# A vision layer on one core: one inverse for all heads on VectorE, outputs with features on partitions, 8 of 20 convolutions on GpSimd

## The chip, the core and the metric

The kernel runs on one core of a Trainium2 chip. The metric is the device time of one execution in microseconds. Two runs of the kernel before gave 195.85 and 196.03 us, median 195.94 us. A difference of about 2% is what a measurement of this kernel tells from none.

## What is computed

A layer of a vision transformer over 16 images of 37 tokens (36 patches and a class token), 256 features:

```
x  = concat(class_token, patches @ W_lin.T + b) + positions
q, k = l2norm(silu(conv4(x @ Wq))), l2norm(silu(conv4(x @ Wk)))   # 8 heads of 128, causal, 4 taps
v  = silu(conv4(x @ Wv))                                          # 8 heads of 64
beta  = 2 * sigmoid(x @ Wb)
alpha = exp(-exp(A_log) * softplus(x @ Wa + dt_bias))
# over the 37 tokens, per image and head:
state = alpha * (state - beta * (state @ k) k^T) + beta * v k^T;  o = state @ q
y  = (o * rsqrt(mean(o*o) + 1e-5) * silu(x @ Wg)) @ Wo
h  = layernorm(x + y);  out = layernorm(h + int8_linear(h))
```

Both kernels replace the walk over tokens by algebra: with K the decayed and scaled products of keys of one image and head (37 x 37, strictly triangular), the outputs are V^T (I + K)^-1 times the decayed query scores. There are 16 x 8 = 128 such problems.

## The kernel before

The engines' programs are written out by hand, each a list of calls of small functions, with semaphores between them (`wait_ge`, `then_inc`). SP issues the loads in one row: patches, then weights by pairs of heads.

TensorE multiplies the patches (L1239), VectorE adds positions (L687), and then the attention goes by 4 pairs of heads. Each pair has 5 chunks of 128 features (k, q, k, q, v). For a chunk TensorE projects (`project`, L1258), ScalarE copies to SBUF with padding (`copy_xp`, L429) and makes the first tap (`tap0`, L438), VectorE adds the other three (`tap`, L698), and ScalarE applies SiLU (L454). 20 chunks make 60 steps on VectorE.

For each head of a pair: alpha is spread over partitions by a matmul and multiplied up by a scan (L740); scores are made by 16 small matmuls per half, 8 images side by side and 2 on top of each other at partitions 0 and 64 (L1315), and decayed on VectorE (L750). The inverse has two levels. Blocks of 10 tokens are gathered (L1348), scaled, spread, replicated to all rows by matmuls (L1332), and inverted on VectorE by 9 products and 9 differences (`sub_product` L817, `sub_difference` L822). Then TensorE makes two products (`z_product`, `p_product`) and three rounds (`inverse_round`, L1383), each followed by a subtraction on VectorE (`w_round`, L863). The lengths of queries are column sums by matmuls of one column (L1324).

Outputs have tokens on partitions (`output`, L1394). They are squared (L478) and copied (L484) by ScalarE and summed by VectorE (L871); GpSimd takes the power -0.5 (`o_scale`, L356) and multiplies (`o_normed`, L364); TensorE transposes them (`o_trans`), and VectorE multiplies the gate (`gated`, L881). GpSimd also takes the power 0.5 of the keys' squared lengths (`k_norm`, L350). The output projection adds the residual in PSUM (`first_out` to `last_out`, L1416 to L1426). Layer norms, the int8 matmul and the stores end the kernel.

## Time and profile before

| what | value |
|---|---|
| median of two runs | 195.94 us |
| the profiled execution | 195.85 us |
| its span in the profile | 194.1 us |
| TensorE, VectorE, ScalarE, GpSimd busy | 168.1, 139.4, 76.4, 48.4 us |
| instructions of TensorE, VectorE, ScalarE, GpSimd | 2688, 344, 148, 54 |
| mean granted clock of TensorE | 0.909 of full |

The profile is of one execution. Its engines are PE (TensorE), PEld (its weight loads), DVE (VectorE), ACT (ScalarE), POOL (GpSimd) and SP. The span goes from the first to the last record; 1.75 us of the execution's time lie around it. A busy time is the sum of an engine's instructions, and says nothing about which engine was waited for; that stands in the chain of waits and in the idle times.

### The profile page before, as it was taken

How to read it: one execution, taken by the hardware profiler on the slowest of the kernel's cores; microseconds unless marked ns; L12 is line 12 of the kernel's file. 1: busy time of each engine (PE TensorE's matmuls, PEld its weight loads, DVE VectorE, ACT ScalarE, POOL GpSimd, SP SyncE). 2: the span in 40 equal slices, each digit the busy share in tenths (PEclk: the TensorE clock that was granted, in tenths of full speed). 3: DMA queues.
4: the chain of work that ended last, by engine and by line, in shares of the span. 5: the costliest groups of instructions: out<-in, count | busy, mean ns of one | idle time of the engine just before them, and what ended most of it. 6: DMA issues, size and time to landing. Idle time of an engine off the chain costs nothing.

```text
span 194.1 us, 6426 instructions
## 1 busy us (share of the span) xinstructions
PE 168.1 (87%) x2688; PEld 124.0 (64%) x2688; DVE 139.4 (72%) x344; ACT 76.4 (39%) x148; POOL 48.4 (25%) x54
## 2 busy tenths in 40 slices
PE   7999993399999799999999999999988999990520
PEld 3777671267757578668789647779767888880310
DVE  0111039988999999999999638999889695138592
ACT  2002693566737473266932021591024204005702
POOL 8100000000600006000500003800771374707251
PEclk9999998559999999999999558999999999999555
DMA  5999930000000000000000000000000000000003
GB/s 129 303 309 298 380 101 0 0 0 3 2 5 0 3 0 3 3 3 3 2 3 3 3 0 3 3 5 5 3 3 0 7 3 3 2 2 0 0 0 125
DMA packets 7027, 8.37 MB, mean 43 GB/s; under 512 B 1439, under 2 KB 5487, under 8 KB 6999
## 3 DMA queue, kind: packets, MB, share of 16 engines
q1 hardware_dynamic: 6373, 7.87, 13.0%
q8 instruction: 21, 0.34, 0.8%
q10 hardware_dynamic: 626, 0.10, 0.3%
q14 instruction: 7, 0.06, 0.1%
HBM read 7.36 MB, written 0.61 MB: 41 GB/s over the span
## 4 chain that ended last, share of the span: by engine, by line
PE 61%; DVE 12%; SPq 9%; issue 8%; DMA 4%; POOL 3%; DVEq 0%; POOLq 0%; ACT 0%; ACTq 0%
PE PA L1258 18%; PE PR L1332 4%; PE PY L1383 4%; PE PS L1383 4%; DMA onw_sb<-onw 4%; DVE conv L698 4%; PE PR L1324 3%; PE PS L1315 3%; PE PY L1315 3%; PE PR L1348 3%; PE PR L1416 2%; PE PA L1340 2%; POOL x_sb L399 2%; DVE tri L822 2%; PE PY L1358 2%
## 5 line engine op out<-in xcount | busy, mean ns | idle before, releaser
L698 DVE SCALAR_TENSOR_TENSOR conv<-xp,tap_sb,conv 128x592 f32<-128x592 f32 x60 | 48.9, 828 | 0.4
L429 ACT ACTIVATE xp<-PA 128x296 f32<-128x296 f32 x40 | 16.7, 420 | 47.9 <-PE PA L1258 45.6
L350 POOL TENSOR_TENSOR kn<-n,half_c 104x16 f32<-104x16 f32 x4 | 12.5, 3135 | 74.5 <-DVE n L766 74.5
L356 POOL TENSOR_TENSOR onrm<-omean,mhalf_c 104x8 f32<-104x8 f32 x8 | 13.1, 1636 | 52.1 <-DVE omean L874 48.1
L1258 PE MATMUL PA<-hT,wq_sb 128*128 128x296 f32 x64 | 19.3, 428 | 2.1 <-ACT xp L429 2.1
L1258 PE MATMUL PA<-hT,wk_sb 128*128 128x296 f32 x64 | 19.8, 444 | 0.0
L438 ACT ACTIVATE conv<-xp,tap_sb 128x592 f32<-128x592 f32 x20 | 15.4, 782 | 0.2
L1258 PEld LDWEIGHTS PA<-hT,wq_sb 128*128 128x128 f32 x64 | 11.4, 189 | 6.5 <-issue 3.4
L1258 PEld LDWEIGHTS PA<-hT,wk_sb 128*128 128x128 f32 x64 | 12.0, 198 | 4.8 <-issue 1.7
L817 DVE TENSOR_TENSOR tmp<-PR,tri 104x144 f32<-104x144 f32 (+8 forms) x36 | 8.6, 239 | 4.2 <-PE PR L1332 2.5
L454 ACT ACTIVATE KQ<-conv 128x592 f32<-128x592 f32 x16 | 11.0, 705 | 1.5 <-DVE conv L698 1.4
L1258 PE MATMUL PA<-hT,wv_sb 128*128 128x296 f32 x32 | 11.4, 490 | 0.0
L822 DVE TENSOR_TENSOR tri<-tri,tmp 104x144 f32<-104x144 f32 (+8 forms) x36 | 9.8, 271 | 0.6
L364 POOL TENSOR_TENSOR ogn<-osb,onrm 104x512 f32<-104x512 f32 x8 | 9.2, 1172 | 1.5 <-PE PA L1402 1.3
L1266 PE MATMUL PA<-hT,wg_sb 128*128 128x296 f32 x32 | 9.3, 423 | 0.0
L1332 PE MATMUL PR<-spr,cst 40*40 40x488 f32 x32 | 9.0, 686 | 0.0
L1258 PEld LDWEIGHTS PA<-hT,wv_sb 128*128 128x128 f32 x32 | 6.7, 223 | 3.5 <-issue 2.2
L464 ACT ACTIVATE gateT<-PA 128x296 f32<-128x296 f32 x8 | 3.3, 416 | 13.9 <-PE PA L1266 13.9
L863 DVE TENSOR_TENSOR W<-Pm,PY 104x320 f32<-104x320 f32 x12 | 5.8, 482 | 3.4 <-PE PY L1383 3.3
L1239 PE MATMUL PA<-x_sb,wlin_sb 128*128 128x288 f32 x24 | 8.1, 423 | 0.0
L863 DVE TENSOR_TENSOR W<-Pm,PS 104x320 f32<-104x320 f32 x12 | 5.8, 483 | 3.1 <-PE PS L1383 3.1
L889 DVE TENSOR_SCALAR wo_sb<-wo_sb,onw_sb 128x1024 f32<-128x1024 f32 x1 | 0.8, 754 | 10.0 <-DMA onw_sb<-onw 10.0
(174 smaller groups left out, 335.2 us busy)
## 6 DMA issues: line engine op xcount, KB each, us to landing
x_sb<-xT SPq DMA_DIRECT2D x12, 144.0 KB, 3.4
wk_sb<-wk SPq DMA_DIRECT2D x4, 256.0 KB, 7.1
wq_sb<-wq SPq DMA_DIRECT2D x4, 256.0 KB, 7.2
wlin_sb<-wlin SPq DMA_DIRECT2D x6, 128.0 KB, 3.4
wv_sb<-wv SPq DMA_DIRECT2D x4, 128.0 KB, 7.1
wg_sb<-wg SPq DMA_DIRECT2D x4, 128.0 KB, 7.0
wo_sb<-wo SPq DMA_DIRECT2D x1, 512.0 KB, 6.8
out_rows<-res SPq DMA_DIRECT2D x1, 384.0 KB, 2.6
```

The lines of the kernel that those rows point to most:

```text
L350: gp.tensor_tensor(kn[v % 2][:, :], n2[:, :], half_c[:, :], ALU.pow).then_inc(kn_made, 1)
L356: gp.tensor_tensor(onrm[h][:, :], omean[h][:, :], mhalf_c[0:ROWS, :], ALU.pow).then_inc(onrm_made[h], 1)
L429: act.activation(dst[:, half * HSEQ:(half + 1) * HSEQ, 0:T], PA[:, half, 0:HTOK].rearrange("p (n t) -> p n t", t=T), ACT.Copy).then_inc(xp ...
L438: act.activation(conv[c][:, :].rearrange("p (n t) -> p n t", t=T), xp[c][:, 0:NSEQ * TP].rearrange("p (n t) -> p n t", t=TP)[:, :, 0:T], A ...
L454: act.activation(dst, src, ACT.Silu).then_inc(silu_done[c], 1)
L698: dve.scalar_tensor_tensor(y_c, xp[c][:, j:j + NSEQ * TP].rearrange("p (n t) -> p n t", t=TP)[:, :, 0:T], tap_sb[:, i:i + 1], y_c, ALU.mul ...
L822: dve.tensor_tensor(tri[:, :, :, 0:m], tri[:, :, :, 0:m], tmp[:, :, :, 0:m], ALU.subtract).then_inc(tri_step, 1)
L863: dve.tensor_tensor(W[h][:, :, :], Pm[h][:, :, :], HOME[h][0:ROWS, 0, 0:NCP * TP].rearrange("p (n t) -> p n t", t=TP), ALU.subtract).then_ ...
L1258: mm = pe.matmul(PA[:, half, 0:HTOK], wt[:, w, k, h * KD:(h + 1) * KD], hT[:, k, half * HTOK:(half + 1) * HTOK], start=(k == 0), stop=(k = ...
L1315: mm = pe.matmul(SC[h][s * SEAT:s * SEAT + TP, n, 0:2 * TP], KQ[h][:, 2 * n + s, 0, :], KQ[h][:, 2 * n + s, :, :].rearrange("p x t -> p (x ...
L1332: mm = pe.matmul(PR[r, h, 0:NCP * NR], cst[r, C_MD:C_MD + TP], spr[h][r, :, :].rearrange("p n r -> p (n r)"), start=True, stop=True)
L1383: mm = pe.matmul(HOME[h][r, 0, n * TP:(n + 1) * TP], Zm[h][r, n, :], moving[r, n, :], start=True, stop=True)
```

## The change

Nearly all of the attention is written anew; patches, layer norms, the int8 part and stores keep their code, on other buffers.

- **One inverse.** Keys' chunks come first. The key products of a pair are copied to SBUF and sent by DMA through memory so that each of the 128 problems has a partition of its own (`store_keys`, `load_keys`). The gates go to the same layout straight from SBUF to SBUF, and one scan of 1600 elements makes all decays. When all pairs are there, VectorE inverts all 128 problems at once, in 36 steps of a product and a subtraction. The inverse goes back through memory: rows 0 to 27 early, 28 to 36 (and padding) at the end.
- **Features on partitions.** Outputs are V^T times a product of inverse and decayed scores, with two heads of 64 features on the partitions, so that no transposition of outputs is needed. Squares are summed over features by a matmul with a block matrix of 1/64 (`o_squares`); queries' squares by a matmul with a matrix of 1e-5 (`query_squares`). The root is ScalarE's: Ln, then Exp with scale -0.5.
- **GpSimd** makes 8 of the 20 convolutions (`BY_POOL`), each of 7 instructions: a multiply for tap 0, and for each other tap a multiply into `prod` and an addition.
- The weight scaling and conversions of VectorE stand behind 24 convolution steps; the gates' matmuls (Wa, Wb) are 4 wide products.

The core of the diff (new functions, and what stood in their place):

```diff
-    sub_product / sub_difference (9 each per pair, blocks of 10), expand, z_masked_out, w_round (3 per head)
+            def inverse_product(m):
+                r, c = T - 1 - m, m + 1
...
+                dve.tensor_tensor(upd[:, 0:r * c].rearrange("p (r c) -> p r c", c=c),
+                                  KKp[:, m, m + 1:T].unsqueeze(2).broadcast_to([P, r, c]),
+                                  Xp[:, m:m + 1, 0:c].broadcast_to([P, r, c]), ALU.mult).then_inc(inv_step, 1)
+            def inverse_update(m):
+                r, c = T - 1 - m, m + 1
+                dve.wait_ge(inv_step, 2 * m + 1)
+                dve.tensor_tensor(Xp[:, m + 1:T, 0:c], Xp[:, m + 1:T, 0:c],
+                                  upd[:, 0:r * c].rearrange("p (r c) -> p r c", c=c), ALU.subtract).then_inc(inv_step, 1)
+BY_POOL = (2, 5, 9, 11, 13, 15, 17, 19)
+            def scaled_tap(i, j):
...
+                gp.tensor_scalar(prod[:, :].rearrange("p (n t) -> p n t", t=T), seats(xp[b][:, j:j + NSEQ * TP])[:, :, 0:T],
+                                 tap_sb[:, i * KS + j:i * KS + j + 1], None, ALU.mult).then_inc(prod_made, 1)
+            def added_tap(i, j):
...
+                gp.tensor_tensor(conv[b][:, :], conv[b][:, :], prod[:, :], ALU.add).then_inc(conv_tap[i], 1)
-                gp.tensor_tensor(onrm[h][:, :], omean[h][:, :], mhalf_c[0:ROWS, :], ALU.pow).then_inc(onrm_made[h], 1)
+            def rms_log(p, half):
+                act.wait_ge(sum_made, 2 * p + half + 1)
+                act.activation(rms[:, p % 2, toks(half)], rms[:, p % 2, toks(half)], ACT.Ln).then_inc(log_made, 1)
+            def rms_scale(p, half):
+                act.wait_ge(log_made, 2 * p + half + 1)
+                act.activation(rms[:, p % 2, toks(half)], rms[:, p % 2, toks(half)], ACT.Exp, scale=-0.5).then_inc(rms_made, 1)
+            act.preload_act_table_set("natural_log_exp_and_others")
+            sp.wait_ge(inv_step, 2 * XROWS - 2)
+            sp.dma_start(x_d[:, 0:XROWS, :], Xp[:, 0:XROWS, :]).then_inc(x_stored, 16)
...
+            sp.wait_ge(inv_step, 2 * T - 2)
+            sp.dma_start(x_d[:, XROWS:TP, :], Xp[:, XROWS:TP, :]).then_inc(x_stored, 16)
+            sp.wait_ge(x_stored, 16 * 2)
+            for g in range(2):
+                for s in range(2):
+                    m = slice(XSPLIT[g], XSPLIT[g + 1])
+                    sp.dma_start(XK[s * SEAT + XROWS:s * SEAT + TP, m, :],
+                                 x_d[s * SEAT:(s + 1) * SEAT, XROWS:TP, :][m].rearrange("m t c -> t m c")).then_inc(x_landed[g], 16)
```

`tap` on VectorE is as before and is called for the other 12 chunks.

The order of VectorE's instructions before, in the middle of the third pair of heads (`tmp` and `tri` are the triangular step, W and Pm the rounds, PR, PS and PY are PSUM):

```order
L817 TENSOR_TENSOR tmp<-PR,tri 104x16x9
L863 TENSOR_TENSOR W1<-Pm1,PY 104x320
L822 TENSOR_TENSOR tri<-tri,tmp 104x16x9
L698 SCALAR_TENSOR_TENSOR conv4<-xp4,tap_sb,conv4 128x592
L817 TENSOR_TENSOR tmp<-PR,tri 104x16x8
L863 TENSOR_TENSOR W1<-Pm1,PY 104x320
L822 TENSOR_TENSOR tri<-tri,tmp 104x16x8
L817 TENSOR_TENSOR tmp<-PR,tri 104x16x7
L698 SCALAR_TENSOR_TENSOR conv3<-xp3,tap_sb,conv3 128x592
```

And now, where the inverse starts (KKp the key products, Dp the decays, Xp the inverse, B4 a PSUM bank, decS the decays in score layout):

```order
L890 TENSOR_TENSOR KKp<-KKp,Dp 128x31x31
L896 TENSOR_TENSOR KKp<-KKp,cs 128x31x31
L926 TENSOR_TENSOR upd<-KKp,Xp 128x70
L933 TENSOR_TENSOR Xp<-Xp,upd 128x35x2
L926 TENSOR_TENSOR upd<-KKp,Xp 128x102
L933 TENSOR_TENSOR Xp<-Xp,upd 128x34x3
L926 TENSOR_TENSOR upd<-KKp,Xp 128x132
L933 TENSOR_TENSOR Xp<-Xp,upd 128x33x4
L926 TENSOR_TENSOR upd<-KKp,Xp 128x160
L868 SCALAR_TENSOR_TENSOR conv2<-xp2,tap_sb,conv2 128x592
L939 TENSOR_TENSOR x_sb<-B4,decS 104x320
L933 TENSOR_TENSOR Xp<-Xp,upd 128x32x5
```

Products and subtractions alternate in one chain, all with both inputs in SBUF (KKp, Xp, upd), with convolution steps between them, where before the products read PSUM and rounds stood between.

GpSimd before, in the first half of the attention:

```order
L350 TENSOR_TENSOR kn0<-n2,half_c 104x16
L350 TENSOR_TENSOR kn1<-n2,half_c 104x16
L356 TENSOR_TENSOR onrm1<-omean1,mhalf_c 104x8
L364 TENSOR_TENSOR ogn<-osb1,onrm1 104x8x64
L356 TENSOR_TENSOR onrm0<-omean0,mhalf_c 104x8
L364 TENSOR_TENSOR ogn<-osb0,onrm0 104x8x64
L350 TENSOR_TENSOR kn0<-n2,half_c 104x16
L350 TENSOR_TENSOR kn1<-n2,half_c 104x16
```

And now, from its first convolution to the start of the second:

```order
L412 TENSOR_SCALAR prod<-xp2,tap_sb 128x592
L421 TENSOR_TENSOR conv2<-conv2,prod 128x592
L412 TENSOR_SCALAR prod<-xp2,tap_sb 128x592
L421 TENSOR_TENSOR conv2<-conv2,prod 128x592
L412 TENSOR_SCALAR prod<-xp2,tap_sb 128x592
L421 TENSOR_TENSOR conv2<-conv2,prod 128x592
L404 TENSOR_SCALAR conv0<-xp0,tap_sb 128x592
L412 TENSOR_SCALAR prod<-xp0,tap_sb 128x592
L421 TENSOR_TENSOR conv0<-conv0,prod 128x592
```

The few powers and multiplies by head have given way to convolutions one behind the other.

ScalarE in the last part of the attention before (osq and osb are the squares and the copies of outputs):

```order
L471 ACTIVATE Pm1<-PY 104x320
L471 ACTIVATE Pm0<-PS 104x320
L464 ACTIVATE gateT<-PA 128x296
L478 ACTIVATE osq0<-PS 104x512
L484 ACTIVATE osb0<-PS 104x512
L478 ACTIVATE osq1<-PY 104x512
L484 ACTIVATE osb1<-PY 104x512
L464 ACTIVATE gateT<-PA 128x296
```

And now, for the last three halves (L618 is Ln, L622 is Exp):

```order
L618 ACT_TABLE_LOAD
L618 ACTIVATE rms<-rms 128x296
L622 ACT_TABLE_LOAD
L622 ACTIVATE rms<-rms 128x296
L618 ACT_TABLE_LOAD
L618 ACTIVATE rms<-rms 128x296
L622 ACT_TABLE_LOAD
L622 ACTIVATE rms<-rms 128x296
L618 ACT_TABLE_LOAD
L618 ACTIVATE rms<-rms 128x296
L622 ACT_TABLE_LOAD
L622 ACTIVATE rms<-rms 128x296
```

A table load stands ahead of each root instruction; from the first square of outputs to the last root there are 16 of them.

## Rows read from the trace of the kernel before

**Rows 1.** The page, busy time of each engine.

```profile
PE 168.1 (87%) x2688; PEld 124.0 (64%) x2688; DVE 139.4 (72%) x344; ACT 76.4 (39%) x148; POOL 48.4 (25%) x54
```

**Rows 2.** Windows by stage: us, then busy of each engine, granted clock, DMA share.

```profile
57.00:149.00 92.00, 89.08 (x1817) 67.18 (x1816) 82.66 (x208) 37.95 (x75) 20.67 (x11) 0.94 0.01 3
149.00:175.00 26.00, 25.48 (x480) 21.55 (x478) 14.16 (x32) 5.33 (x11) 10.74 (x8) 1.00 0.01 3
175.00:194.10 19.10, 3.91 (x20) 2.15 (x20) 12.20 (x47) 7.64 (x18) 8.64 (x12) 0.61 0.10 32
```

**Rows 3.** The chain that ended last, shares by engine (the page).

```profile
PE 61%; DVE 12%; SPq 9%; issue 8%; DMA 4%; POOL 3%; DVEq 0%; POOLq 0%; ACT 0%; ACTq 0%
```

**Rows 4.** Timeline of ScalarE and VectorE around the first convolution steps.

```profile
19.23 0.79 ACT L438 ACTIVATE conv<-xp,tap_sb 128x592 f32<-128x592 f32 x1
27.33 0.75 DVE L889 TENSOR_SCALAR wo_sb<-wo_sb,onw_sb 128x1024 f32<-128x1024 f32 x1 [10.04 <-DMA onw_sb<-onw]
28.00 1.70 DVE L698 SCALAR_TENSOR_TENSOR conv<-xp,tap_sb,conv 128x592 f32<-128x592 f32 x2
```

**Rows 5.** The page: GB/s in 40 slices; queues (packets, MB, share); issues (us to landing).

```profile
GB/s 129 303 309 298 380 101 0 0 0 3 2 5 0 3 0 3 3 3 3 2 3 3 3 0 3 3 5 5 3 3 0 7 3 3 2 2 0 0 0 125
...
q10 hardware_dynamic: 626, 0.10, 0.3%
...
out_rows<-res SPq DMA_DIRECT2D x1, 80.0 KB, 2.2
```

**Rows 6.** Groups by shape: line, engine, out<-in, count | busy us, mean ns | idle before.

```profile
L698 DVE SCALAR_TENSOR_TENSOR conv<-xp,tap_sb,conv 128x592 f32<-128x592 f32 x60 | 48.9, 828 | 0.4
...
L822 DVE TENSOR_TENSOR tri<-tri,tmp 104x144 f32<-104x144 f32 x4 | 1.2, 305 | 0.1
...
L822 DVE TENSOR_TENSOR tri<-tri,tmp 104x16 f32<-104x16 f32 x4 | 0.7, 180 | 0.0
...
L740 DVE TENSOR_TENSOR_SCAN dec<-PR,cst 104x320 f32<-104x320 f32 x8 | 6.4, 812 | 0.0
...
L399 POOL TENSOR_TENSOR x_sb<-x_sb,fv_sb 128x256 f32<-128x256 f32 x4 | 2.8, 722 | 0.0
...
L329 POOL MEMSET xp<- 128x643 f32 x5 | 2.9, 633 | 0.3 <-POOLq L1689 0.3
...
L350 POOL TENSOR_TENSOR kn<-n,half_c 104x16 f32<-104x16 f32 x4 | 12.5, 3135 | 74.5 <-DVE n L766 74.5
...
L356 POOL TENSOR_TENSOR onrm<-omean,mhalf_c 104x8 f32<-104x8 f32 x8 | 13.1, 1636 | 52.1 <-DVE omean L874 48.1 <-PE PA L1402 4.0
...
L429 ACT ACTIVATE xp<-PA 128x296 f32<-128x296 f32 x40 | 16.7, 420 | 47.9 <-PE PA L1258 45.6 <-DVE conv L698 2.2
```

**Rows 7.** Timeline of VectorE and GpSimd where both work.

```profile
121.02 0.83 DVE L698 SCALAR_TENSOR_TENSOR conv<-xp,tap_sb,conv 128x592 f32<-128x592 f32 x1
121.10 1.64 POOL L364 TENSOR_TENSOR ogn<-osb,onrm 104x512 f32<-104x512 f32 x1
...
144.32 2.04 POOL L364 TENSOR_TENSOR ogn<-osb,onrm 104x512 f32<-104x512 f32 x2 [1.34 <-PE PA L1402]
144.41 1.05 DVE L822 TENSOR_TENSOR tri<-tri,tmp 104x80 f32<-104x80 f32 x1
145.38 0.47 DVE L863 TENSOR_TENSOR W<-Pm,PS 104x320 f32<-104x320 f32 x1
```

**Rows 8.** Groups by line: ScalarE's table loads in the gates.

```profile
L494 ACT ACT_TABLE_LOAD x1 | 1.3, 1283 | 0.0
L498 ACT ACT_TABLE_LOAD x1 | 1.3, 1283 | 0.0
```

**Rows 9.** The chain in order of time: start, us, 32 small matmuls each.

```profile
108.47 1.22 PE PS L1383 x32
...
118.39 0.74 PE PS L1383 x32
```

**Rows 10.** Timeline of TensorE, the last output projection.

```profile
174.34 0.59 PE L1426 MATMUL PS<-wo_sb,OT 128*80 128x256 f32 x2
```

More of the change, by code:

```diff
@@ new lines, in gates, with side @@
+            def gates(p, half):
+                pe.wait_ge(wg_loaded, 16)
+                j = half + 2 * (p % 2)
+                take(j, gate_silu, 2 * p + half + 1)
+                for k in range(DC):
+                    mm = pe.matmul(B[j][:, 0:HTOK], wg_sb[:, p, k, :], hT[:, k, half * HTOK:(half + 1) * HTOK],
+                                   start=(k == 0), stop=(k == DC - 1))
+                mm.then_inc(gate_done, 1)
+            def side(g):
+                return slice(g * SEAT, g * SEAT + TP)
@@ new lines, in output @@
+            def output(p, half):
+                pe.wait_ge(m_copied, 2 * p + half + 1)
+                pe.wait_ge(r_made, 2 * p + half + 1)
+                take(2 + half, og_made, 2 * p + half + 1)
+                for n in range(HSEQ):
+                    for g in range(2):
+                        at = half * HSEQ + n
+                        mm = pe.matmul(PO[half][g * VD:(g + 1) * VD, n * T:(n + 1) * T], R[side(g), p, at, :],
+                                       Ms[side(g), (p % 2) * NSEQ + at, 0:T], start=True, stop=True)
+                mm.then_inc(o_done, 1)
@@ new lines, in _ @@
+            project(11, 0)
+            project(11, 1)
+            project(12, 0)
+            query_scores(0, 0)
+            query_squares(0, 0)
+            query_scores(0, 1)
+            query_squares(0, 1)
+            project(12, 1)
+            v_trans(0, 0)
+            v_trans(0, 1)
+            gates(1, 0)
+            gates(1, 1)
+            gates(2, 0)
+            gates(2, 1)
+            gates(3, 0)
+            gates(3, 1)
+            project(13, 0)
+            project(13, 1)
```

2097 lines of the change are left out of this document (948 added, 1149 removed).

## The prediction

> **What bounds the kernel now.** I read the page's busy times first, then a table of windows by stage, the chain of waits, the groups of instructions by shape, and last the timeline where VectorE and GpSimd work together. The page shows TensorE busy for 87% of the span, VectorE for 72%, ScalarE for 39%, GpSimd for 25% [rows 1]. The windows show why: from 57 to 149 us TensorE is busy for 89.1 of 92 us and VectorE for 82.7, with 1817 matmul instructions against 208 on VectorE [rows 2]. The chain passes between both, TensorE 61% [rows 3]. So the middle costs 92 us because a chain of small matmuls and a chain of VectorE edits alternate. The last 19 us (layer norms, FFN) are the same code in both kernels. The profiled execution took 195.85 us for a span of 194.1 us, so 1.75 us lie around the span; the median of the runs shown is 195.94 us. All sums below are made against the 195.85 us.
>
> **The change, stage by stage.** I follow the time through five stages.
>
> *Start.* Before, the first convolution step on VectorE starts at 28.0 us although its input was written at 19.2 to 20.0 us, because a weight scaling queued ahead waits for the last load until 27.3 us [rows 4]. The change moves it behind 24 convolution steps. The new early wait is that of softplus on the four small SBUF to SBUF transfers of the gates, which SP issues behind all weights: 12 pieces of 147, 6 of 131, 8 of 262 and 2 of 524 KB make 5.8 MB, and at the pace of the loads before (5.0 MB in four slices of 4.85 us, then 380 GB/s [rows 5]) they are through at about 22 us, so with a landing of some 2 us VectorE gets on at about 24 us.
>
> *Convolutions up to the inverse.* One step on VectorE takes 0.81 us (828 ns, starts a little closer) [rows 6]. Ahead of the inverse stand 24, of which two are done by 24 us: 22 x 0.81 = 17.8 us. The scan over 1600 elements is not in the trace; at the row's 812 ns for 320 it is between 1.7 us (1600 x 0.97 + 165 ns, a tensor_tensor) and 4.1 us (5 x 812 ns). I take 3.4, near to the scan's own row. Small pieces (gates, weights) add 3 us. That ends at 48 us; the keys of the last pair need SiLU, scores, copy, a store and a load (2.2 us each to land by the row of the small stores [rows 5], plus issue), so without GpSimd's interference the inverse starts at 52 us.
>
> *Interference.* GpSimd now makes 8 convolutions of 7 instructions each, one behind the other. The timeline shows what it does to VectorE: a VectorE subtraction with both inputs in SBUF, 0.24 us long by its size (165 ns and 0.97 ns for each of 80 elements, worked out below), took 1.05 us when it met a GpSimd multiply at 144.4 us, and ended 0.12 us after it; at 121.1 us it was the other way round, GpSimd's multiply took 1.64 instead of 1.02 us behind a convolution step; an instruction with an input in PSUM passes unharmed [rows 7]. So the two exclude each other, and every convolution step and every instruction of the new inverse has two SBUF inputs. At 144.4 us VectorE lost 1.05 - 0.24 = 0.81 of GpSimd's 1.02 us; with 0.06 us for the next VectorE instruction to be there, a GpSimd instruction of length d costs VectorE d - 0.27 us. For d: a multiply of 128x256 takes 0.72, of 104x512 with one repeated input 1.02 undisturbed (half of 2.04 [rows 7]; the former [rows 6]); 128x592 with two inputs lies between 1.12 and 1.66 us, and I take 1.42. The one-input multiply is in no row: at least a memset (633 ns for 643 elements, so 0.55), at most the two-input price, 1.42 us. I take 0.70, near the memset. A convolution is then 4 x 0.70 + 3 x 1.42 = 7.1 us, the mean instruction 1.01 us, and costs VectorE 0.74 us. Before the inverse 21 such instructions run, of which 5 fall where VectorE waits for the last copies: 16 x 0.74 = 12 us. The inverse starts at about 65 us.
> The Trainium skill ("SBUF — State Buffer", Who interferes with whom) says that the pair of ports is held for the whole instruction. The trace agrees that one blocks the other, but not for all 1.02 us: VectorE lost 0.81 us. By the rule's 1.01 us for each of 51 instructions the total would be 14 us more.
>
> *The inverse.* 72 dependent instructions, a product and a subtraction of (36 - m)(m + 1) elements for m = 0 to 35, 8436 in all. The rows of the old triangular step give 180 ns for 16 and 305 ns for 144 elements, so 165 ns + 0.97 ns each, and 0.04 us to the next [rows 6]. That is 72 x 0.205 + 2 x 8436 x 0.00097 = 14.8 + 16.4 = 31.2 us. Between them stand 12 convolution steps (10 us), the key scalings (2 x 222, 2 x 961 and some short ones, 4.5 us) and 6 decayed scores at 0.47, like the PSUM one in [rows 7] (2.8 us): 48.6 us. GpSimd's power of 37 elements takes some 6 us (3.1 for 16, 1.6 for 8 [rows 6]) and doesn't block; then the other 35 instructions fall all into the chain: 35 x 0.74 = 26 us. The inverse ends at 65 + 49 + 26 = 140 us. TensorE, which bound this stretch, is not late here: its inverse rounds, gathers and replications are gone.
>
> *Way out.* The rows of the inverse go to memory and back: issue, store, two loads, 5.5 us. Then products, outputs, squares, and a root by Ln and Exp. The build shows 16 table loads between the 16 root instructions, one ahead of each, and no load in the attention's last part before. One load takes 1283 ns, and before there was one each time the function went from Exp to Ln and back to Exp [rows 8]. ScalarE's work is 8 copies at 0.43, 8 squares and 16 root steps at 0.42 [rows 6], 16 loads at 1.28: 3.5 + 10.1 + 20.5 = 34.1 us. First matmuls after a pause run at the lower clock; the same 32 took 1.22 and 0.74 us [rows 9]: 6 us from landing to the first square. ScalarE is then without a break until the last root but for some 1.5 us, and 4 of its copies (1.8 us) lie in the 6 us: 5.5 + 6 + (34.1 - 1.8) + 1.5 = 45 us, and a multiply and the last three output products, 2 us. The output sums are complete at 140 + 47 = 187 us. Before, 26 us lay between the inverse's last triangle and this point (149 to 175 [rows 2, 10]).
> The Trainium skill ("ScalarE: Activation LUTs", Table sets: the hidden batching unit) says that Ln followed by Exp needs one load, as one set has both. By that rule 15 of the loads go and the sum is 19 us less. The trace of before shows a load at that very step, from Exp to Ln, and the build of the change has them in its last part (in its gates, behind the load written by hand, it has none); so the rule gets a small chance below.
>
> *End.* From there to the end of the span before: 194.1 - 174.9 = 19.2 us [rows 10], unchanged.
> Sum: 187 + 19.2 = 206.2 us span, + 1.75 = 208 us. I round down to 206, since some of the loads will lie beside waits (one at least, ahead of the first root).
>
> **Rivals.**
> (a) GpSimd runs beside VectorE at no cost. Then 12 + 26 = 38 us go: 168 us. For it: the power instructions in the trace block nothing. Against it: the places in [rows 7], all with inputs of some hundred elements. Faster.
> (b) The loads aren't paid: one set serves both functions, or ScalarE waits anyway where they stand. Minus 19: 187 us. For it: other waits in that phase, since outputs of late heads depend on earlier ones. Against: without loads I count 28 us for the phase, of them 14 ScalarE; with them ScalarE is the longest. This is the other side: faster as soon as more than 14 of the 20.5 us are hidden or absent, about 11 of the 16 loads, since 206 - 14 = 192.
> (c) GpSimd's one-input multiply is as slow as its two-input one, 1.42 us. Then 32 instructions cost 0.72 more, of which some 29 are felt: + 21 = 227 us.
> (d) The middle goes well on VectorE but the way to memory is slow: 5120 pieces of 160 bytes for the decay, 3584 and 1536 for the inverse. ScalarE's queue moved 626 packets of some 160 bytes in 0.3% of 16 engines' span, 15 ns each [rows 5]; so 1536 on 12 engines take 2 us, counted. At four times this price it is + 6 us, still slower.
>
> **How the numbers follow.** The forecast (both the exclusion and the loads are felt) has 0.65, with its own range of 192 to 220: the inverse's start and POOL's lengths are worth 10 us either way, the tail 4. (a) 0.09, (b) 0.14, (c) and (d) 0.12. A measurement of this kernel can tell about 2% from no change, so 192.0 and 199.9 us are the bounds. Faster: (a), most of (b), and 0.04 of the forecast: 0.24. Within 2%: 0.13 of the forecast and 0.02 of (b): 0.15. Slower: 0.61. Below 182 lie (a) and little of (b), above 222 most of (c): the range is 182 to 222.
>
> **What would show it.** In the profile after: VectorE's first convolution step at about 21 us; steps beside GpSimd at 1.3 to 1.9 us instead of 0.83 by their mean; the inverse's subtractions at 0.2 to 0.5 us where GpSimd is idle and near 1.2 where not; the first product at about 65 us, the last subtraction at about 140; in the last phase 16 loads of 1.28 us with ScalarE busy throughout, from there 19 us to the end. I am wrong if GpSimd's convolutions and undisturbed inverse instructions stand side by side, if its one-input multiply isn't near 0.70 us, or if between the last subtraction and the layer norm less than 35 us pass.

## The result and the profile after

The changed kernel takes 224.22 us (median of 11 runs, 223.78 to 229.12) against 195.94 us before. The ratio is 1.1475, with a 95% interval of 1.144 to 1.151: slower by 15%. The forecast was 206.0 us with a range of 182 to 222; the direction came, the size did not. Some runs of these kernels, of before as well, were disturbed (a lower TensorE clock, times some per cent longer); ratios leave them out, medians don't.

The page of the changed kernel: busy time, two of the rows in 40 slices, and the shares of the chain that ended last.

```profile
PE 149.1 (67%) x1664; PEld 109.5 (49%) x1664; DVE 131.4 (59%) x220; ACT 103.2 (46%) x188; POOL 124.8 (56%) x96
...
POOL 8300399998069999979999999970000000001751
PEclk9999999769599799999857585576998559696755
...
POOL 52%; PE 21%; ACT 14%; issue 7%; DVE 2%; DMA 2%; POOLq 1%; SPq 1%; DVEq 0%; ACTq 0%
POOL prod L412 21%; POOL conv L421 18%; POOL conv L404 7%; PE B L1229 5%; ACT L618 4%; PE B L1262 4%; ACT L622 3%; POOL kabs L425 3%; PE B L1312 2%; PE B L1335 2%; PE B L1324 2%; PE B L1360 2%; ACT rms L622 2%; ACT rms L618 2%; DMA wlin_sb<-wlin 2%
```

Before, the chain ran through TensorE for 61% [rows 3]. Now it runs through GpSimd for 52%, although GpSimd is busy for 56% of the span and TensorE for 67%. The slices show GpSimd at 9 in most slices up to two thirds of the span, and nothing of it behind that until the last tenth. The stages in windows (us; busy time and instructions of each engine; granted clock; DMA):

```profile
77.00:145.00 68.00, 44.06 (x496) 31.45 (x492) 62.80 (x90) 26.49 (x53) 63.66 (x34) 0.78 0.09 18
145.00:162.00 17.00, 11.12 (x309) 10.86 (x310) 4.93 (x9) 5.63 (x11) 4.31 (x3) 0.80 0.17 32
162.00:183.50 21.50, 18.71 (x314) 15.41 (x311) 5.13 (x12) 14.16 (x22) 0.00 (x0) 0.72 0.01 2
183.50:205.00 21.50, 14.98 (x102) 10.29 (x101) 6.31 (x17) 17.98 (x23) 0.00 (x0) 0.82 0.00 1
205.00:223.50 18.50, 4.24 (x21) 2.15 (x20) 11.54 (x47) 7.59 (x18) 8.70 (x12) 0.59 0.10 33
```

From 77 to 145 us VectorE is busy for 62.8 and GpSimd for 63.7 of 68 us: both are full. In [rows 2] that pair was TensorE and VectorE. GpSimd's groups by shape (count; busy us, mean ns of one; idle before); its power of 37 elements takes 6.3 us more:

```profile
L412 POOL TENSOR_SCALAR prod<-xp,tap_sb 128x592 f32<-128x592 f32 x24 | 47.6, 1982 | 1.6
L421 POOL TENSOR_TENSOR conv<-conv,prod 128x592 f32<-128x592 f32 x24 | 40.2, 1675 | 4.0 <-POOL prod L412 2.8
L404 POOL TENSOR_SCALAR conv<-xp,tap_sb 128x592 f32<-128x592 f32 x8 | 15.0, 1879 | 27.1 <-ACT xp L552 27.1
```

The one-input multiply takes 1982 ns by its mean. Of the groups' time a convolution takes 47.6 + 40.2 + 15.0 = 102.8 us over 8, or 12.9 us. Two places show who was waited for before the inverse (VectorE: start, length, idle before and its releaser):

```profile
67.51 3.56 DVE L868 SCALAR_TENSOR_TENSOR conv<-xp,tap_sb,conv 128x592 f32<-128x592 f32 x3 [6.26 <-ACT conv L561]
74.47 1.40 DVE L873 TENSOR_SCALAR n<-KKp 128x37 f32<-128x37 f32 x1 [3.41 <-DMA KKp<-kk_d]
...
77.36 0.20 DVE L926 TENSOR_TENSOR upd<-KKp,Xp 128x36 f32<-128x36 f32 x1
```

VectorE stood still for 6.26 us for ScalarE's first tap, which itself waits behind GpSimd in ScalarE's order, and then 3.41 us for the last keys. The first product is at 77.36. The end of the middle, all engines (start, length, engine, line, out<-in, idle before and its releaser):

```profile
148.10 1.48 POOL L421 TENSOR_TENSOR conv<-conv,prod 128x592 f32<-128x592 f32 x1 [0.17 <-POOL prod L412]
148.33 1.31 DVE L933 TENSOR_TENSOR Xp<-Xp,upd 128x36 f32<-128x36 f32 x1
...
149.62 0.71 ACT L577 ACTIVATE vT<-conv 128x592 f32<-128x592 f32 x1 [7.70 <-POOL conv L421]
...
150.86 5.51 PE L1312 MATMUL B<-ident,vT 64*40 64x64 f32 x128 [6.64 <-ACT Kt L592]
152.51 1.71 SPq L358 DMA_DIRECT2D XK<-x_d  x4
...
158.28 2.86 PE L1324 MATMUL B<-x_sb,XK 40*40 40x40 f32 x128
```

GpSimd's last addition (148.10 + 1.48) and VectorE's last update (148.33 + 1.31) end within 0.1 us of each other, at 149.6. ScalarE's SiLU of the last chunk has waited 7.7 us for GpSimd; TensorE's last transposes wait for ScalarE's copy right behind that SiLU (L592, 150.23); the products that need the inverse begin only behind them at 158.28, though the inverse's last loads were issued by 154.2. So part of the memory round trip is hidden behind GpSimd's last chunk. The beginning of the way out on ScalarE, and TensorE's last output products:

```profile
163.47 1.28 ACT L618 ACT_TABLE_LOAD   x1
164.77 0.45 ACT L618 ACTIVATE rms<-rms 128x296 f32<-128x296 f32 x1
165.24 1.28 ACT L622 ACT_TABLE_LOAD   x1
...
202.39 2.93 PE L1360 MATMUL B<-wo_sb,Kt 128*128 128x256 f32 x6 [2.39 <-DVE Kt L959]
```

Each root instruction of 0.45 us has a load of 1.28 us ahead of it, 16 in all, as the forecast counted them. The first LayerNorm deviation on GpSimd comes at 205.50 us, and the span ends at 223.5.

By the forecast's stages: the first product came at 77.4 us (forecast 65), the inverse took 72.2 us (75) and ended at 149.6 (140), from there to the last output product passed 55.7 us (47), and the end took 18.2 us (19.2). The sum of misses is 12.4 - 2.8 + 8.7 - 1.0 = 17.3 us, and with the 2 us that I rounded away 19.3, the distance from 206 to this execution's 225.28 us.

### The profile page after: what moved, and what is told of

It reads as the page before. It is cut to its first block, busy times and chain, and to the rows that moved or that the text cites. A ratio compares the mean times of both kernels' runs of the same rounds, so it can differ in the third digit from the quotient of the medians.

```text
span 223.5 us, 4236 instructions
## 1 busy us (share of the span) xinstructions
PE 149.1 (67%) x1664; PEld 109.5 (49%) x1664; DVE 131.4 (59%) x220; ACT 103.2 (46%) x188; POOL 124.8 (56%) x96
## 4 chain that ended last, share of the span: by engine, by line
POOL 52%; PE 21%; ACT 14%; issue 7%; DVE 2%; DMA 2%; POOLq 1%; SPq 1%; DVEq 0%; ACTq 0%
POOL prod L412 21%; POOL conv L421 18%; POOL conv L404 7%; PE B L1229 5%; ACT L618 4%; PE B L1262 4%; ACT L622 3%; POOL kabs L425 3%; PE B L1312 2%; PE B L1335 2%; PE B L1324 2%; PE B L1360 2%; ACT rms L622 2%; ACT rms L618 2%; DMA wlin_sb<-wlin 2%
## 5 line engine op out<-in xcount | busy, mean ns | idle before, releaser
L868 DVE SCALAR_TENSOR_TENSOR conv<-xp,tap_sb,conv 128x592 f32<-128x592 f32 x36 | 40.8, 1142 | 19.5 <-ACT conv L561 18.9
L412 POOL TENSOR_SCALAR prod<-xp,tap_sb 128x592 f32<-128x592 f32 x24 | 47.6, 1982 | 1.6
L421 POOL TENSOR_TENSOR conv<-conv,prod 128x592 f32<-128x592 f32 x24 | 40.2, 1675 | 4.0 <-POOL prod L412 2.8
L404 POOL TENSOR_SCALAR conv<-xp,tap_sb 128x592 f32<-128x592 f32 x8 | 15.0, 1879 | 27.1 <-ACT xp L552 27.1
L933 DVE TENSOR_TENSOR Xp<-Xp,upd 128x36 f32<-128x36 f32 (+17 forms) x36 | 28.5, 793 | 1.0
L1293 PE MATMUL B<-Qt,Kt 128*40 128x40 f32 x256 | 9.6, 265 | 19.2 <-ACT Qt L577 19.2
L926 DVE TENSOR_TENSOR upd<-KKp,Xp 128x36 f32<-128x36 f32 (+17 forms) x36 | 20.1, 558 | 3.5
L1262 PE MATMUL B<-hT,wq_sb 128*128 128x296 f32 x64 | 19.9, 460 | 1.6 <-ACT xp L552 1.6
L552 ACT ACTIVATE xp<-B 128x296 f32<-128x296 f32 x40 | 15.4, 414 | 8.4 <-PE B L1262 8.4
L1360 PE MATMUL B<-wo_sb,Kt 128*128 128x256 f32 (+1 forms) x40 | 14.5, 510 | 3.5 <-DVE Kt L959 3.5
L1262 PE MATMUL B<-hT,wk_sb 128*128 128x296 f32 x64 | 16.7, 417 | 0.0
L1262 PEld LDWEIGHTS B<-hT,wq_sb 128*128 128x128 f32 x64 | 13.1, 212 | 7.0 <-issue 4.0
L946 DVE TENSOR_TENSOR Kt<-B,gateT 128x296 f32<-128x296 f32 x8 | 3.5, 460 | 19.2 <-ACT osq L614 19.2
```

Source lines behind the costliest of these rows:

```text
L404: gp.tensor_scalar(conv[b][:, :].rearrange("p (n t) -> p n t", t=T), seats(xp[b][:, 0:NSEQ * TP])[:, :, 0:T], tap_sb[:, i * KS:i * KS + 1] ...
L412: gp.tensor_scalar(prod[:, :].rearrange("p (n t) -> p n t", t=T), seats(xp[b][:, j:j + NSEQ * TP])[:, :, 0:T], tap_sb[:, i * KS + j:i * KS ...
L421: gp.tensor_tensor(conv[b][:, :], conv[b][:, :], prod[:, :], ALU.add).then_inc(conv_tap[i], 1)
L552: act.activation(dst[:, half * HSEQ:(half + 1) * HSEQ, 0:T], B[(2 * i + half) % 4][:, 0:HTOK].rearrange("p (n t) -> p n t", t=T), ACT.Copy ...
L868: dve.scalar_tensor_tensor(y, seats(xp[b][:, j:j + NSEQ * TP])[:, :, 0:T], tap_sb[:, i * KS + j:i * KS + j + 1], y, ALU.mult, ALU.add).the ...
L926: dve.tensor_tensor(upd[:, 0:r * c].rearrange("p (r c) -> p r c", c=c), KKp[:, m, m + 1:T].unsqueeze(2).broadcast_to([P, r, c]), Xp[:, m:m ...
```

## The experiments

Two theories had to be told apart. *The hold*: VectorE can't work beside GpSimd, so its line gets longer (the forecast's). *The length*: GpSimd's own line is too long, and its results are waited for. A third question was what the table loads and the memory traffic cost.

**One table set for Ln and Exp.**

```diff
+            act.preload_act_table_set("natural_log_exp_and_others")
             rms_log(0, 0)
```

> Edit: one table set that holds both Ln and Exp is loaded by hand ahead of the first root, so that one load stands there in place of 16; nothing else changes. In the profile of the changed kernel 16 loads of 1283 ns stand between 163.5 and 201.3 us, 20.5 us. Loads are paid (forecast's term): 15 x 1.28 = 19.2 us less, 205 us. Loads partly hidden: ScalarE was idle for 1.15 + 0.63 + 3.43 + 1.29 = 6.5 us between 171 and 180 us, where it waits for TensorE, so 10 to 14 us less, 210 to 214 us. Loads hidden (rival b): no change, 224 us.

206.5 us (206.22 to 207.04), ratio to before 1.053 [1.049, 1.057]: 17.7 us less than the changed kernel. 15 loads are gone. From the first square to the first deviation pass 24.4 us in place of 43.4. The loads are paid, nearly in full.

**GpSimd's instructions short: both kinds, one kind, the other.** Each on one sequence of 16 (in the additions `[:, 0:T]`, in the multiplies `[:, 0:1, :]`), which leaves out 15 of 16 parts of that work; what is waited for stays.

> Leaves out: GpSimd's 8 convolutions work on one sequence of 16 only (128x37 in place of 128x592), same 56 instructions and waits. This takes away both GpSimd's own length and what it does to VectorE. GpSimd theory and port theory both: VectorE waits for nothing late before the inverse, the first inverse product comes at 50 to 58 us (77.4 in the changed kernel), the inverse takes the 48.6 us of the forecast's sum, and the end comes at 170 to 182 us. If neither counts and the chain of inverse instructions is by itself slower than its rows said, the inverse still takes 72 us and the end comes at 200 us or more.

> Leaves out: only GpSimd's one-input multiplies (32) work on one sequence; its 24 additions stay whole. GpSimd has 32 x 1.9 = 61 us less to do, and still holds VectorE up with its additions. Additions block, multiplies don't (what single rows of the changed kernel look like): VectorE loses up to 24 x 1.2 = 28 us against the kernel with both short, so the end comes 15 to 28 us later than there, 190 to 205 us. Both block alike, each by its length less 0.27 us (forecast's rule): 24 x 1.2 again, the same 190 to 205 us; the kernel with short additions tells these two apart.

> Leaves out: only GpSimd's 24 additions work on one sequence; its 32 one-input multiplies stay whole (1.76 us each, 56 us). Multiplies don't block VectorE: convolution steps stand at 0.83 us and small inverse instructions at 0.2 to 0.5 us beside them, and the end comes within 6 us of the kernel with both short, but for GpSimd's own length (8 x 7 = 56 us + 8 x 3 x 0.2 us, which fits before the inverse's end). Multiplies block by their length less 0.27 us: 32 x 1.49 = 48 us lost, of them some 40 felt, so the end comes 30 us or more later than with both short, over 205 us.

One execution each: 191.17, 213.34 and 202.61 us. None lies where it was expected: both short and short multiplies came later than said (170 to 182, 190 to 205), short additions between the two theories. VectorE's line in them, read from its groups and timeline:

| GpSimd's whole instructions | 36 conv steps, us | 72 of the inverse, us | first product | last update ends | time |
|---|---|---|---|---|---|
| none | 29.8 | 29.1 | 69.1 | 117.0 | 191.2 |
| multiplies | 34.0 | 34.1 | 73.0 | 128.3 | 202.6 |
| additions | 41.1 | 38.5 | 73.4 | 137.6 | 213.3 |
| both (changed kernel) | 40.8 | 48.6 | 77.4 | 149.6 | 224.2 |

Undisturbed, the 72 instructions took 29.1 us (forecast 31.2) and the inverse with all that stands in it 48.0 us (48.6). The hold is real, and falls on the additions above all: 24 of them added 11.3 + 9.4 = 20.7 us of VectorE time, 0.86 us each; 32 multiplies added 4.2 + 5.0 = 9.2, 0.29 us each. The expectation for the short additions said over 205 us if multiplies held VectorE by their length less 0.27 us; they don't. But the three kernels also shorten GpSimd's own line, so none of them takes the hold away and keeps the length. The other way round, the kernel with short multiplies says something. Its last addition and VectorE's last update:

```profile
117.39 1.50 POOL L423 TENSOR_TENSOR conv<-conv,prod 128x592 f32<-128x592 f32 x1 [0.17 <-POOL prod L414]
137.41 0.20 DVE L935 TENSOR_TENSOR Xp<-Xp,upd 128x36 f32<-128x36 f32 x1
```

GpSimd was done 18.7 us before the inverse, so its length didn't set the end, and still the kernel took 22 us more than with both short, 20.6 of them up to the last update: that is the hold of the 24 additions. A stretch of the changed kernel shows the difference between the two kinds:

```profile
86.12 1.67 POOL L421 TENSOR_TENSOR conv<-conv,prod 128x592 f32<-128x592 f32 x1
86.12 0.38 DVE L933 TENSOR_TENSOR Xp<-Xp,upd 128x210 f32<-128x210 f32 x1
86.60 1.45 DVE L926 TENSOR_TENSOR upd<-KKp,Xp 128x232 f32<-128x232 f32 x1
...
91.57 1.79 POOL L412 TENSOR_SCALAR prod<-xp,tap_sb 128x592 f32<-128x592 f32 x1
...
92.05 0.57 DVE L926 TENSOR_TENSOR upd<-KKp,Xp 128x252 f32<-128x252 f32 x1
...
93.18 0.44 DVE L926 TENSOR_TENSOR upd<-KKp,Xp 128x270 f32<-128x270 f32 x1
93.53 1.43 POOL L421 TENSOR_TENSOR conv<-conv,prod 128x592 f32<-128x592 f32 x1 [0.17 <-POOL prod L412]
93.66 1.61 DVE L933 TENSOR_TENSOR Xp<-Xp,upd 128x270 f32<-128x270 f32 x1
```

From 86.12 GpSimd adds, and VectorE's product, 0.38 us by its neighbour, takes 1.45. From 91.57 it multiplies with a scalar, and VectorE's products and updates pass in 0.42 to 0.57 us (two shown); by their size they take 0.41 and 0.43, so the first lost 0.16 us. At 93.53 it adds again, and an update takes 1.61.

**GpSimd's length without the hold, and the hold without the length.** Powers of a few elements take about as long as the multiplies and additions, and don't hold VectorE.

```diff
-                gp.tensor_tensor(conv[b][:, :], conv[b][:, :], prod[:, :], ALU.add).then_inc(conv_tap[i], 1)
+                gp.tensor_tensor(conv[b][:, 0:7], half_c[:, 0:7], half_c[:, 0:7], ALU.pow).then_inc(conv_tap[i], 1)
```

> Leaves out: each of GpSimd's 56 convolution instructions is a power of 9 elements (in place of a multiply) or 7 (in place of an addition), which by the rows of such powers takes 1.4 to 1.8 us, about as long, but doesn't hold VectorE up; all waits on GpSimd stay. So this keeps GpSimd's own length and takes only the exclusion away. Theory that the exclusion alone sets the middle: the inverse takes 48 us, ends at 117 to 125 us, and the kernel 191 to 197 us. Theory that GpSimd's own length is a second bound of its own: the inverse ends at 125 us or earlier all the same, but the last convolution ends at 138 to 148 us, its SiLU releases the last transposes only then, and the kernel takes 210 to 222 us.

222.58 and 222.68 us. Its groups on GpSimd and VectorE, and ScalarE's SiLU of the last chunk:

```profile
L413 POOL TENSOR_TENSOR prod<-half_c 128x9 f32<-128x9 f32 x24 | 45.5, 1896 | 1.3
L421 POOL TENSOR_TENSOR conv<-half_c 128x7 f32<-128x7 f32 x24 | 39.7, 1655 | 3.9 <-POOL prod L413 2.7
```

```profile
L868 DVE SCALAR_TENSOR_TENSOR conv<-xp,tap_sb,conv 128x592 f32<-128x592 f32 x36 | 29.6, 832 | 34.3 <-ACT conv L561 33.7
L933 DVE TENSOR_TENSOR Xp<-Xp,upd 128x36 f32<-128x36 f32 (+17 forms) x36 | 14.5, 404 | 1.1
L926 DVE TENSOR_TENSOR upd<-KKp,Xp 128x36 f32<-128x36 f32 (+17 forms) x36 | 14.5, 402 | 3.5
```

```profile
146.12 0.71 ACT L577 ACTIVATE vT<-conv 128x592 f32<-128x592 f32 x1 [8.17 <-POOL conv L421]
```

VectorE is undisturbed (832 and about 403 ns a piece), and its inverse ends at 136.8 us, some 13 us earlier than in the changed kernel. Yet the time falls by 1.6 us only: ScalarE waits 8.17 us for GpSimd's last convolution, and its SiLU starts at 146.1 in place of 149.6. With this length and no hold the kernel is nearly as slow as with both, so the length, with everything that waits in order behind it, is a cost of its own. But the length is not all GpSimd's. Undisturbed, the real instructions would take 32 x 1.76 + 24 x 1.43 = 90.6 us; in the changed kernel they take 102.8, as VectorE holds them up too, and the powers here take 99.7 (45.5 + 39.7, and 14.5 for the first taps). With the undisturbed length the kernel would take some 9 us less than 222.6, about 213 us: an estimate, since no run had that length without the hold. The counterpart:

```diff
+                    gp.tensor_scalar(prod[:, :], spare[:, :], tap_sb[:, j:j + 1], None, ALU.mult).then_inc(spare_made, 1)
...
+                        gp.tensor_tensor(spare[:, :], spare[:, :], prod[:, :], ALU.add).then_inc(spare_made, 1)
```

> Edit: all convolutions on VectorE (212.9 us), and GpSimd does 56 instructions of the old kinds and lengths on a buffer that nobody waits for. This keeps the exclusion and takes GpSimd's results off every path. By the runs with one kind short, the 24 additions held VectorE up by 16 us within the inverse and the 32 multiplies by 7; VectorE is now busier, so 24 to 38 us more than with all on VectorE alone, 237 to 251 us. If what slowed VectorE in the changed kernel was the waits for GpSimd's results, it stays at 213 us.

235.43 and 237.08 us, 23.3 us more than the kernel with all convolutions on VectorE (below), just under the 237 to 251 us that were expected if the hold is what counts.

```profile
L842 DVE SCALAR_TENSOR_TENSOR conv<-xp,tap_sb,conv 128x592 f32<-128x592 f32 x60 | 70.9, 1191 | 6.7 <-ACT conv L527 5.4
L900 DVE TENSOR_TENSOR upd<-KKp,Xp 128x36 f32<-128x36 f32 (+17 forms) x36 | 22.5, 624 | 3.0
L907 DVE TENSOR_TENSOR Xp<-Xp,upd 128x36 f32<-128x36 f32 (+17 forms) x36 | 19.5, 543 | 1.0
```

Undisturbed, 60 steps take 49.4 us and the 72 instructions 28.9 (the last version below); here 70.9 and 42.0, so VectorE lost 34.6 us. The hold, with nobody waiting for GpSimd's convolutions, costs 23 us by itself. That kernel's VectorE has 24 steps more to do than the changed one's, so the 23 us are not the hold's share there. What these runs and the end at 149.6 say together: GpSimd's length and the held VectorE run side by side and end together. Taking the hold away alone gained 1.6 us. Taking only GpSimd's length away, with exactly the full hold, was not run, but two kernels lie on both sides of it. With 20.7 us of hold (short multiplies) 213.3 us passed, and with 43.0 us (two-input multiplies, below) 231.0; in both GpSimd was done 19 to 21 us before VectorE. On the straight line between them the changed kernel's 30.5 us give 221 us, an estimate, so the hold alone would be nearly enough too. Not run either: fewer convolutions on GpSimd, and another order of ScalarE's instructions, so that less waits behind GpSimd's results.

**All 20 convolutions on VectorE.** The first taps of the 8 go to ScalarE, the 24 steps into VectorE's order in the order of chunks.

```diff
-BY_POOL = (2, 5, 9, 11, 13, 15, 17, 19)
+BY_POOL = ()
```

> Edit: GpSimd's 8 convolutions go to VectorE (24 more steps), their first tap to ScalarE (8 more instructions of 0.79 us); the results are the same. By the kernel with both of GpSimd's operations short (191.2 us, VectorE 36 steps): 9 of the steps stand before the inverse, where VectorE waited 14 us for keys but where 6 of them delay the keys themselves: + 5 us; 15 stand in the inverse, 15 x 0.81 = 12 us, and 3 steps of chunk 10 move there, 2.4 us: 191 + 5 + 14 = 210 us. Forecast's exclusion (mean 0.74 us for each of 56 GpSimd instructions, 38 us in all, against 20 us of added steps): 224 - 38 + 20 = 206 us. If GpSimd's help is worth its price: 224 us or more.

> Edit: all convolutions on VectorE as in the run before, and one table load in place of 16. The two gains lie one behind the other in the program, so they should add: 17.7 us less than with all convolutions on VectorE alone, 192 us. If the loads were only felt because something else was late, less than 12 us of it shows, 198 us or more.

212.9 us, ratio to before 1.083 [1.073, 1.093]: 11.3 us less than the changed kernel, with GpSimd's help taken away, and 3 to 7 us more than the two sums expected. And with one table set 202.0 us, ratio 1.030 [1.016, 1.044]: the gains add, but the second is 11 us, not 17.7. TensorE's granted clock goes with the difference. The first part of the way out in windows, first with one set and GpSimd's convolutions, then with one set and none:

```profile
162.00:174.00 12.00, 12.00 (x308) 10.06 (x305) 3.94 (x10) 6.89 (x15) 0.00 (x0) 1.00 0.02 4
```

```profile
145.40:162.00 16.60, 16.60 (x242) 13.07 (x241) 3.54 (x8) 6.36 (x13) 0.00 (x0) 0.50 0.01 2
```

In the first the granted clock is at 1.00 (the higher level, 2.4 GHz) and 12 us hold 308 matmuls; in the second it is at 0.50 (1.2 GHz) for 16.6 us that hold 242, and TensorE is busy throughout. There the loads would have been partly hidden. So the 17.7 us include what the higher clock gave once the loads were gone: in the changed kernel it was 0.50 from 174 to 183.5 us, with TensorE busy throughout. Why the chip granted the lower level there is open.

**The decay's load behind the keys**, in the changed kernel and in the one with all three edits.

```diff
-            load_decay()
             for p in range(2, NPAIR):
                 store_keys(p)
                 load_keys(p)
+            load_decay()
```

> Edit: SP issues the two loads of the decay (2 x 400 KB in 5120 pieces) behind the stores and loads of the last keys, not between those of the second and the third pair. In the profile of the changed kernel the third store of keys, issued at 59.3 us, is done only at 66.3 us, 7 us against 2.7 for the first, and the last keys' load starts at 70.6 although they were copied at 64.4. Theory that the decay's load delays the keys: the first inverse product comes 3 to 4 us earlier (77.4 to 74), the end 1 to 4 us earlier, 220 to 223 us (GpSimd's own last convolution, which ended at 149.6 together with the inverse, may hold it at 224 less the part that its power starts earlier). Theory that the keys wait for ScalarE and GpSimd alone: no change, 224 us.

> Edit: all convolutions on VectorE, one table load, and the decay's load behind the keys. VectorE waited 14.3 us for the last keys in the kernel with both operations short, most of it since the decay's pieces stood ahead of them; with 24 more steps part of this wait is work. Theory that the queue is what keeps the keys: 3 to 6 us less than the run before, 186 to 189 us. Otherwise the same, 192 us.

In the changed kernel: 225.14 us, the same. The first product came at 74.3, 3.1 us earlier as expected, and the inverse ended at 151.0, 1.3 later: the gain met VectorE's wait of 3.81 us for ScalarE's first tap of chunk 12, which stands in ScalarE's order behind the SiLU of chunk 9, GpSimd's:

```profile
84.34 0.83 DVE L868 SCALAR_TENSOR_TENSOR conv<-xp,tap_sb,conv 128x592 f32<-128x592 f32 x1 [3.81 <-ACT conv L561]
```

This already spoke for the length. With GpSimd out of the way the same edit gave 193.32 us (189.87 to 194.87) against 202.0, ratio to before 0.972 [0.952, 0.992] against 1.030 (186 to 189 us were expected), and the first product came at 63.3 in place of 69.3. SP's queue, changed kernel first, then this one (start of the issue, its length):

```profile
59.27 3.85 SPq L316 DMA_DIRECT2D kk_d<-XK  x1
66.29 0.86 SPq L321 DMA_DIRECT2D KKp<-kk_d  x2
```

```profile
49.75 0.49 SPq L316 DMA_DIRECT2D kk_d<-XK  x1
52.64 0.85 SPq L321 DMA_DIRECT2D KKp<-kk_d  x2
```

The third store was done at 66.3, when SP could go on, 7 us after its issue, behind the decay's 5120 pieces; without them ahead, at 52.6, 2.9 us after.

**More work where VectorE waits for keys** (chunks 10 and 11 ahead of the inverse), twice:

```diff
             tap(9, 3)
+            tap(10, 1)
...
+            tap(11, 3)
             key_squares()
```

> Edit: the kernel with all convolutions on VectorE, one table load and the decay last, and chunks 10 and 11 convolved ahead of the inverse instead of in it: 6 steps, 6 x 0.81 = 4.9 us, go into the 8.0 us that VectorE waits there for the last keys. Theory that VectorE's own line from the first product to the last update sets the end: 4 to 5 us less than that kernel, 186 us. If the way out or TensorE sets it, less than 2 us.

> The kernel with chunks 10 and 11 ahead of the inverse once more, since five of its six times of before lay 2 to 4% above the sixth, 181.9 us. Expected: the undisturbed times at 182 to 184 us, 7% under the kernel before (196 us).

187.96 us (181.88 to 189.46) and 186.86 us (184.48 to 188.83). The second has the ratio to before 0.9475 [0.937, 0.958]. It is the best version, 5% under the kernel before, though not the 7% that I expected.

**TensorE kept busy in its longest pause.**

```diff
+            for i in range(36):
+                pe.matmul(B[0][:, :], warm[:, 0:P], warm[:, :], start=True, stop=True)
             query_scores(3, 0)
```

> Edit: the kernel with all convolutions on VectorE, one table load and the decay last, plus 36 matmuls of zeros (128x512 bf16) that TensorE does in a pause of 12.3 us before the last query scores (109 to 122 us); their output is used by nothing. In that kernel the granted clock is 0.50 for the 17.4 us from the first square on, in which TensorE is busy throughout, and from square to statistics pass 34.5 us; in the kernel with one table load alone it was 1.00 there and 24.4 us pass. Theory that the way out there is bound by TensorE at the lower clock, after the pause: with the pause filled the clock is 1.00 in more of this stretch and 3 to 9 us go. Rival, that ScalarE's chain of Ln and Exp sets it: no change, and none if the clock stays low all the same.

193.82 us (189.19 to 196.03), ratio to before 0.968 [0.962, 0.973], against 0.972 without: no difference. The 36 matmuls filled 7.7 us of the pause and left 4.3, and in the profiled execution the granted clock of the 16.7 us from the first square on was 0.50 all the same. That execution was the longest of the seven, 196.03 us, and the clock of the shorter ones in this stretch isn't on record. So it stays open what the clock depends on there.

**GpSimd's multiply in two other forms**, in the changed kernel: neighbouring elements, and two inputs.

```diff
-                gp.tensor_scalar(prod[:, :].rearrange("p (n t) -> p n t", t=T), seats(xp[b][:, j:j + NSEQ * TP])[:, :, 0:T],
+                gp.tensor_scalar(prod[:, :], xp[b][:, j:j + NTOK],
```

> Leaves out: GpSimd's one-input multiplies read 592 neighbouring elements instead of 16 rows of 37 out of 40, so those convolutions are of shifted data; all else is the changed kernel. One of them took 1.76 us undisturbed, where GpSimd's two-input addition of as many neighbouring elements took 1.43. If the rows of 37 make the difference, they take 1.0 to 1.45 us, GpSimd has 32 x 0.3 us = 10 us or more less to do, and the end comes 3 to 10 us earlier. If not, 1.76 us and 224 us.

```diff
+                gp.tensor_tensor(prod[:, :].rearrange("p (n t) -> p n t", t=T), seats(xp[b][:, j:j + NSEQ * TP])[:, :, 0:T],
+                                 tap_sb[:, i * KS + j:i * KS + j + 1].unsqueeze(2).broadcast_to([P, NSEQ, T]), ALU.mult)
```

> Edit: GpSimd's multiplies take the tap as a second input repeated along the row (tensor_tensor) in place of a scalar for each partition (tensor_scalar); results are the same. If the scalar form is what is slow, they take about 1.43 us, like the addition, and then hold VectorE up as the addition does (about 1.2 us each): GpSimd has 10 us less to do, VectorE loses up to 32 x 0.9 us more, and the end comes 0 to 15 us later. If a second input costs and rows of 37 do, 1.76 us or more each and 230 us or more.

With neighbouring elements 1.76 us undisturbed and 225.27 us: the rows of 37 cost nothing. With two inputs:

```profile
60.33 1.17 POOL L412 TENSOR_TENSOR prod<-xp,tap_sb 128x592 f32<-128x592 f32 x1
61.64 1.44 POOL L421 TENSOR_TENSOR conv<-conv,prod 128x592 f32<-128x592 f32 x1
```

```profile
L868 DVE SCALAR_TENSOR_TENSOR conv<-xp,tap_sb,conv 128x592 f32<-128x592 f32 x36 | 46.5, 1306 | 10.1 <-ACT conv L561 9.5
```

1.17 us undisturbed, a third less than the scalar form, below even what I had expected, and the kernel takes 231.02 us. GpSimd is busy for 17 us less (85.7 against 102.8), VectorE's 36 steps for 5.7 more (46.5) and its 72 instructions of the inverse for 6.8 more (55.4), and the end comes 6.8 us later. GpSimd's last convolution ended at 134.5, the last update at 155.7, so here VectorE's line alone sets the end. Against both kinds short VectorE took 16.7 + 26.3 = 43.0 us more; less the additions' 20.7, that is 0.70 us for each of the 32 multiplies. Both inputs in SBUF, the form holds VectorE for 0.6 of its length, as the addition does (0.86 of 1.43).

## Why the prediction missed

**Start.** Right: VectorE's first step came at 22.7 us (forecast 21). The loads that I listed sum to 5.7 MB and not 5.8, which moves nothing.

**GpSimd's one-input multiply.** This is the step that failed. I took 0.70 us, "near the memset", with 1.42 as the upper bound; it takes 1.76 undisturbed and 1.98 by its mean. The bound was wrong because I assumed that one input can't cost more than two. A convolution took 12.9 us, not 7.1. The kernel with short multiplies shows what the size was worth: there they take 0.81 us by their mean, near my 0.70, GpSimd's convolutions 62.9 us in all, and the last update ends at 137.6, where I had said 140. One execution took 213.3 us, so the multiply's size accounts for some 11 of the 18 us between forecast and result, and the rest lies behind the inverse. That the 137.6 is so near 140 is luck: the first product came 8 us late (73.4), and the inverse took 11 us less than my 75.

**What a longer instruction does.** Rival (c) had the slow multiply, and gave 227 us, near the measured time, but by luck, for its way was wrong: it priced the length as more hold on VectorE. The scalar form holds VectorE for 0.29 us each, not for its length less 0.27. What its length does is fill GpSimd. The forecast never summed GpSimd's own line: 8 x 7.1 + 6 = 63 us would have fitted easily. In fact 102.8 + 6.3 us of work, with its waits (7.8 us for chunk 9's input the longest), ran from 26.1 to 149.6. With that length and no hold it was 222.6 us: GpSimd's line, as long as it is there, bounds the middle by itself, followed by ScalarE and TensorE, which do their work in a fixed order behind its results.

**Interference.** Its sum was near, its makeup wrong: I expected 12 us before the inverse and 26 in it, 38 in all. VectorE's 36 steps and 72 instructions took 11.0 + 19.5 = 30.5 us more than with both kinds short. The first product came 8 us later than there and the inverse took 24 us longer, but this is not the hold alone: with the length and no hold they were 6 and 13 us, waits for ScalarE behind GpSimd. And I had the hold go one way; GpSimd's own instructions took 12 us more as well. The Trainium skill ("SBUF — State Buffer", Who interferes with whom) says that a VectorE instruction with two SBUF inputs contends with a GpSimd instruction that reads SBUF. For the additions the trace agrees where they meet (1.45 and 1.61 us at 86.6 and 93.7, where the instructions next to them take 0.38 and 0.44). For the scalar multiplies it hardly does: products and updates pass beside one, and a multiply costs VectorE 0.29 us of its 1.76.

**Inverse.** Right without the hold: 48.6 us by the forecast, 48.0 measured. With it 72.2 us against 75 is partly luck, since waits behind GpSimd's length stand where I had the hold. It started 12 us late, and not because of GpSimd: that took 8 us where I had allowed 12. With both kinds short the first product came at 69.1 where the forecast had 52 without interference. VectorE was done with its own steps at 53.1 (forecast 48; 4.6 us of it are waits for ScalarE's first taps), and then waited for the last keys:

```profile
67.37 0.19 DVE L875 TENSOR_SCALAR n<-KKp 128x37 f32<-128x37 f32 x1 [14.25 <-DMA KKp<-kk_d]
```

I had priced the keys' trip as one store and one load, 2.2 us each to land and their issue. SP works in order, so the last pair's store waits until the third pair's has landed and its load is issued, and the decay's load stands ahead of both. Moving that load behind the keys brought the first product 3.1 us forward in the changed kernel and 6.0 with all convolutions on VectorE.

**Way out.** The loads were sized right (15 of them gave back 17.7 us in the changed kernel, 11 where TensorE then ran mostly at the lower clock), so rival (b) falls; 55.7 us passed against 47. Of the 8.7 us, some 5 are ScalarE's own waits: 6.5 us between 171 and 180, where I allowed 1.5. In the 21.5 us around them TensorE works through outputs and products at a granted clock of 0.72. Of the rest 1.0 lies before the first square, 1.5 behind the last root, and the others are instructions a little longer than their rows. I took 6 us from the landing to the first square because first matmuls after a pause run at the lower clock, and named [rows 9] for it. That is a wrong reading of them: the slower 32 matmuls there (granted clock 0.50 from 108.4 to 110 us) follow 15 us in which TensorE paused for no more than 0.3 us.

The Trainium skill ("ScalarE: Activation LUTs", Table sets: the hidden batching unit) says that Ln followed by Exp needs one load. That holds only once the set with both is loaded by hand: left to itself the build loads a set for each, 16 in all; with the one line it is 1.

**Rivals.** (a) falls: with nobody waiting for GpSimd's convolutions its hold still cost 23 us. (d) is right in kind, the traffic of the decay delays the keys, and counts for nothing in the changed kernel, where GpSimd is later anyway.

## What to carry to other kernels

When work is given to a helper engine, sum its own line from first input to last result as carefully as the main engine's, and ask who waits in order behind its results; what it takes from the others is only half of the account. A form that isn't in any row has no upper bound from a "bigger" one: measure it. And removing one of two costs that run side by side can show nearly nothing (1.6 us without the hold), so test a kernel with each of them alone before calling either the cause.
